# A linear-attention and sign-FFN layer on one core: order of work written out, last batch by tile, batch 1 transposed on TensorE, normalising moved to ScalarE

## The edit

The loop over rounds is replaced on every engine by an order of tasks written out for all batches, with a table of PSUM banks by task and batch; waits that followed from the loop's order are written out with it. Batch 1 is transposed on TensorE from fp32 and split on its way out of PSUM, not by DMA transposes. `norm_y` and all of `norm2` run on ScalarE. Batch 7 has tasks of its own from the group norm on: statistics straight from PSUM, its affine steps on VectorE, the two halves of y and then single tiles of 128 tokens through output projection, layer norm, transposition on TensorE, FFN, sum and store; VectorE also does bias and sum of half of batch 6. Between the last tasks TensorE runs `spin`, products of weights into PSUM that nothing reads. The diff, cut to its core:

```diff
+        BANKS = {
+            ("R0", 0): 6, ("R1", 0): 7, ("V1", 0): 6, ("T0", 1): 7, ("T1", 1): 6, ("V0", 1): 7, ("K0", 1): 6,
+            ("Q0", 1): 7, ("K1", 1): 6, ("Q1", 1): 7, ("V1", 1): 6, ("R0", 1): 7, ("R1", 1): 6, ("K0", 2): 7,
...
+            ("W1", 6): 6, ("F0", 5): 7, ("F1", 5): 6, ("F0", 6): 7, ("F1", 6): 6,
+        }
+        BANKS.update({("Q0", 0): 0, ("Q1", 0): 1, ("K0", 0): 2, ("K1", 0): 3, ("V0", 0): 7, ("T0", 0): 6, ("T1", 0): 7})
+        LAST = B - 1
...
+                for done in (q_ps, k_ps, v_ps):
+                    sp.wait_ge(done, 2 * b - 2)
                 for part, done in enumerate((xh_sb, xl_sb)):
-                    sp.wait_ge(done, b)
...
+            def store_last(t):
+                sp.wait_ge(*LAST_RES[t])
+                sp.dma_start(out_v[LAST][:, t, :], res[LAST % 2][:, t, :]).then_inc(stored[LAST % 2], 16)
...
+            load_x(4); transpose_x(2); load_x(5); transpose_x(3); load_x(6); load_x(7); transpose_x(4)
+            transpose_x(5); transpose_x2(0); transpose_x(6); transpose_x2(1); store(0); load_x1(3); transpose_x(7)
+            transpose_x2(2); load_x1(4); transpose_x2(3); load_x1(5); store(1); store(2); transpose_x2(4)
+            load_x1(6); store(3); transpose_x2(5); store(4); load_x1(7); transpose_x2(6); store(5); store(6)
+            store_last(0); store_last(1); store_last(2); store_last(3)
...
+            def x_transposes(b, half):
+                n = bank(f"T{half}", b, first_xl, 2 * b + half + 1)
+                pe.wait_ge(xn_ok, 2 * b + half + 1)
+                for j in range(2):
+                    for k in range(KC):
+                        mm = pe.transpose(ps[:, n, j * D + k * P:j * D + (k + 1) * P], xn[:, 2 * half + j, chunk(k)], ident)
+                mm.then_inc(xT_ps, 1)
+
+            def last_out(t):
+
+                pe.wait_ge(masked, NT * B)
+                pe.wait_ge(yl_sb, 2 * LAST + t // 2 + 1)
+                i = 0
+                for py, pw in PARTS:
+                    for k in range(KC):
+                        mm = pe.matmul(ps[:, t, 0:D], (yh, yl)[py][:, k, chunk(t)], wo16[:, pw, k, :],
+                                       start=(i == 0), stop=(i == 3 * KC - 1))
+                        i += 1
+                mm.then_inc(wo_ps, 1)
+
+            def last_transposes(t):
+                if t < 2:
+                    pe.wait_ge(gn_st, GN_VAR * B)
+                    pe.wait_ge(y_sb, 2 * B)
+                else:
+                    pe.wait_ge(hi_sb, LAST + t - 1)
+                    pe.wait_ge(lo_sb, LAST + t - 1)
+                pe.wait_ge(*LAST_X2[t])
+                for k in range(KC):
+                    mm = pe.transpose(ps[:, Y + t % 2, chunk(k)], xn2[:, t, chunk(k)], ident)
+                mm.then_inc(x2T_ps, 1)
+
+            def last_ffn(t):
+                pe.wait_ge(x1_sb, NT * LAST + t + 1)
+                pe.wait_ge(hi_sb, LAST + t + 1)
+                pe.wait_ge(lo_sb, LAST + t + 1)
+                i = 0
+                for part in range(2):
+                    for k in range(KC):
+                        mm = pe.matmul(ps[:, t, D:2 * D], x2T[:, part, t, k, :], wsign[:, k, :],
+                                       start=(i == 0), stop=(i == 2 * KC - 1))
+                        i += 1
+                mm.then_inc(ffn_ps, 1)
+
+            def spin(times, n=3):
+
+                pe.wait_ge(masked, NT * B)
+                if n > 3:
+                    pe.wait_ge(y_sb, 2 * B)
+                for _ in range(times):
+                    pe.matmul(ps[:, n, :], w16T[0][:, 0, 0, 0:P], w16T[1][:, 0, :, :].rearrange("p k d -> p (k d)"),
+                              start=True, stop=True, skip_group_check=True)
+
...
+            reach_transpose(); k_transposes(0, 0); scores(0, 0); k_transposes(0, 1); project_v(0, 1); reach_spread()
+            x_transposes(1, 0); x_transposes(1, 1); additions(0); scores(0, 1); project_v(1, 0); project_k(1, 0)
+            project_q(1, 0); project_k(1, 1); project_q(1, 1); project_v(1, 1); outputs(0, 0); scores(1, 0)
+            k_transposes(1, 0); k_transposes(1, 1); outputs(0, 1); project_k(2, 0); additions(1); project_q(2, 0)
...
+            additions(7); scores(7, 1); out_projection(5, 1); ffn(4, 0); ffn(4, 1); outputs(7, 0); outputs(7, 1)
+            spin(3); out_projection(6, 0); head_averages(7, 0); out_projection(6, 1); head_averages(7, 1); spin(14)
+            ffn(5, 0); ffn(5, 1); spin(2); last_out(0); last_out(1); spin(10, Y + 1); last_out(2); last_out(3)
+            spin(3, Y + 1); last_transposes(0); ffn(6, 0); ffn(6, 1); last_transposes(1); last_ffn(0)
+            last_transposes(2); last_transposes(3); last_ffn(1); last_ffn(2); last_ffn(3)
...
+            def second_x_low(half):
+                dve.wait_ge(first_xh, KC + half + 1)
+                dve.tensor_tensor(xT[1][:, 1, two(half), :, :].rearrange("p j k t -> p (j k t)"),
+                                  ps[:, task_bank(f"T{half}", 1), :],
+                                  xT[1][:, 0, two(half), :, :].rearrange("p j k t -> p (j k t)"),
+                                  ALU.subtract).then_inc(first_xl, 1)
...
+            def last_stats(pair):
+
+                if pair == 0:
+                    dve.wait_ge(y_sb, 2 * LAST + 1)
+                    for g in range(KC):
+                        dve.bn_stats(gst_last[:, g, 0, :], y[LAST % 2][:, g, 0:D]).then_inc(gn_st, 1)
+                else:
+                    dve.wait_ge(y_ps, 2 * LAST + 2)
+                    for g in range(KC):
+                        for c in range(2):
+                            ins = dve.bn_stats(gst_last[:, g, 1 + c, :], ps[:, Y + 1, c * D + g * P:c * D + (g + 1) * P])
+                        ins.then_inc(gn_st, 1)
...
+            def last_y_low(p):
+                dve.wait_ge(*LAST_YN[p])
+                dve.wait_ge(yh_sb, 2 * LAST + p + 1)
+                at = slice(p * D, (p + 1) * D)
+                dve.tensor_tensor(yl[:, :, at], yn[:, :, at], yh[:, :, at], ALU.subtract).then_inc(yl_sb, 1)
+
+            def last_residual(t):
+                dve.wait_ge(wo_ps, 2 * LAST + t + 1)
+                if t == 0:
+                    dve.wait_ge(x1_in[LAST % 3], 16 * (LAST // 3 + 1))
+                dve.scalar_tensor_tensor(x1[LAST % 3][:, t, :], ps[:, t, 0:D], out_scale[:, :], x1[LAST % 3][:, t, :],
+                                         ALU.mult, ALU.add, accum_out=sum3[:, t:t + 1]).then_inc(x1_sb, 1)
+
...
+            def last_low(t):
+                dve.wait_ge(hi_sb, LAST + t + 1)
+                if t == 0:
+                    dve.wait_ge(ffn_ps, 2 * LAST)
+                dve.tensor_tensor(x2T[:, 1, t, :, :], ps[:, Y + t % 2, 0:D].rearrange("p (k t) -> p k t", k=KC),
+                                  x2T[:, 0, t, :, :], ALU.subtract).then_inc(lo_sb, 1)
+
+            def last_scale(t):
+                dve.wait_ge(ffn_ps, 2 * LAST + t + 1)
+                if t % 2 == 0:
+                    dve.wait_ge(*RES_6[t // 2])
+                dve.tensor_tensor(f[:, t, :], ps[:, t, D:2 * D], rows_f[:, 0, :], ALU.mult).then_inc(ffn_sb, 1)
+
+            def last_bias(t):
+                dve.wait_ge(ffn_sb, 2 * LAST + t + 1)
+                dve.tensor_tensor(f[:, t, :], f[:, t, :], rows_f[:, 1, :], ALU.add).then_inc(bias_dve, 1)
+
...
+            def last_sum(t):
+                dve.wait_ge(clip_sb, 2 * LAST + t + 1)
+                dve.wait_ge(stored[LAST % 2], 16 * (LAST // 2))
+                dve.tensor_tensor(res[LAST % 2][:, t, :], f[:, t, :], x1[LAST % 3][:, t, :], ALU.add).then_inc(res_dve, 1)
+
...
+            clip(4, 1); gn_variance(7); mean2(6, 0); residual(6, 2); residual(6, 3); mean2(6, 1)
+            last_affine_steps(); variance2(6); last_norm_y(0); scale_ffn(5, 0); last_y_low(0); scale_ffn(5, 1)
+            last_residual(0); last_residual(1); last_mean(0); last_mean(1); x2_low(6); last_y_low(1); clip(5, 0)
+            last_variance(0); clip(5, 1); last_residual(2); last_mean(2); last_shift(0); last_residual(3)
+            last_mean(3); last_variance(1); scale_ffn(6, 0); scale_ffn(6, 1); last_shift(1); last_low(0)
+            last_low(1); dve_bias(6, 1); clip(6, 0); clip(6, 1); dve_sum(6, 0); last_low(2); last_low(3)
+            last_scale(0); last_scale(1); last_bias(0); last_scale(2); last_scale(3); last_bias(2); last_bias(3)
+            last_clip(0); last_clip(1); last_clip(2); last_clip(3); last_sum(0); last_sum(1); last_sum(2)
+            last_sum(3)
...
+            def norm_y(b, g):
+                act.wait_ge(affine, 5 * (b + 1))
+                need(act, yl_sb, 2 * (b - 1) + g + 1)
+                act.activation(yn[:, g, :], y[b % 2][:, g, :], ACT.Identity, bias=gbias[:, g:g + 1],
+                               scale=gscale[:, g:g + 1]).then_inc(yn_sb, 1)
+
             def square_x1(b, j):
-                if not live(b):
-                    return
                 if j % 2 == 0:
                     act.wait_ge(nm2_ok, 2 * b + j // 2 + 1)
```

(110 more changed lines are left out.)

441 lines of the change are left out of this document (209 added, 232 removed), and 10 rows, old and new, of the table BANKS.

## The program it belongs to

```python
def attn(x):                              # x: layernorm of the batch, (L, D)
    q, k, v = (heads(x @ W.T) for W in (Wq, Wk, Wv))
    # per head h and token t:  S = gamma_h * S + k_t v_t^T ;  y_t = q_t S
    y = scan(step, S0, (q, k, v))
    y = (y - mean(y)) * rsqrt(var(y) + EPS)    # group norm: over all tokens and channels of a head
    return (y * gn_weight + gn_bias) @ Wo.T
def ffn(x):                               # w = +1 or -1 by the sign of weights
    return clip((x @ w.T) * scale + bias, -100, 100)
x = x + attn(layernorm(x))
x = x + ffn(layernorm(x))
```

## The kernel as it stood

| what | value |
|---|---|
| time, median of 3 (lowest, highest) | 228.52 us (228.2, 230.94) |
| the profiled execution: time, span | 227.31 us, 224.9 us |
| TensorE busy, share of span | 172.3 us, 77% |
| VectorE | 174.4 us, 78% |
| ScalarE | 121.3 us, 54% |
| GpSimd | 120.8 us, 54% |

### Its profile

The page is one execution under the profiler, slowest core; times in us unless marked ns, Lnnn a source line. Parts: engine busy times, 40 slices in busy tenths (PEclk is TensorE's granted clock), DMA queues, the critical chain, the costliest instruction groups (busy, mean ns, idle before and its releaser), DMA issues. The chain is left out here.

```text
span 224.9 us, 6527 instructions
## 1 busy us (share of the span) xinstructions
PE 172.3 (77%) x2611; PEld 125.2 (56%) x2611; DVE 174.4 (78%) x395; ACT 121.3 (54%) x316; POOL 120.8 (54%) x178
## 2 busy tenths in 40 slices
PE   0478429989999999999999999899998638081140
PEld 0445316756786776777686767667876525061120
DVE  2997145868778989999999999998898894773441
ACT  2496637637739868865794576248346515315000
POOL 2106060335333851967699679239346836947553
PEclk9999957999999999999999999999999976678575
DMA  5973089053332065044449195550406225232422
GB/s 197 355 224 112 3 210 304 10 136 50 36 107 51 19 127 132 14 70 76 122 125 132 55 182 46 98 161 31 83 15 189 50 47 187 48 48 93 95 93 93
DMA packets 47118, 23.75 MB, mean 106 GB/s; under 512 B 32368, under 2 KB 46448, under 8 KB 47088
## 3 DMA queue, kind: packets, MB, share of 16 engines
q1 hardware_dynamic: 47088, 23.34, 43.3%
HBM read 11.27 MB, written 4.19 MB: 69 GB/s over the span
## 5 line engine op out<-in xcount | busy, mean ns | idle before, releaser
L294 PE MATMUL ps<-xT,w16T 128*128 128x512 f16 x192 | 47.9, 388 | 7.3 <-DMA xT<-xt 6.1
L529 DVE TENSOR_TENSOR probs<-ps,sq 128x1024 f32<-128x1024 f32 x32 | 38.3, 1219 | 4.5 <-PE ps L343 4.5
L294 PEld LDWEIGHTS ps<-xT,w16T 128*128 128x128 f16 x192 | 18.1, 101 | 25.9 <-issue 8.7
L1024 POOL TENSOR_TENSOR res<-f,x 128x512 f32<-128x512 f32 x16 | 20.5, 1286 | 20.4 <-DVE f L630 20.4
L873 ACT ACTIVATE unread<-x,nm 128x256 f32<-128x256 f32 x32 | 16.0, 501 | 26.4 <-DVE nm L603 26.4
L411 PE MATMUL ps<-wo,yh 128*128 128x256 f16 x128 | 21.1, 292 | 9.0 <-DVE yl L585 8.6
L427 PE MATMUL ps<-wsign,x2T 128*128 128x256 f16 x128 | 19.1, 305 | 10.2 <-DMA x2T<-x2t 9.8
L1017 POOL TENSOR_TENSOR f<-f,rows_f 128x512 f32<-128x512 f32 x16 | 22.4, 1416 | 5.1 <-DVE f L623 5.1
L315 PE MATMUL ps<-w16T,xT 128*128 128x256 f16 x192 | 23.6, 273 | 0.0
L427 PEld LDWEIGHTS ps<-wsign,x2T 128*128 128x128 f16 x128 | 13.7, 111 | 15.8 <-issue 10.3
L585 DVE TENSOR_TENSOR yl<-yn,yh 128x512 f16<-128x512 f32 x16 | 18.0, 1125 | 3.9 <-POOL yn L993 3.9
(11 more groups left out here) (107 smaller groups left out, 378.2 us busy)
## 6 DMA issues: line engine op xcount, KB each, us to landing
x<-x SPq DMA_DIRECT2D x8, 512.0 KB, 5.1
res_out<-res SPq DMA_DIRECT2D x8, 512.0 KB, 3.2
xs<-x SPq DMA_DIRECT2D x7, 512.0 KB, 3.9
xs<-x SPq DMA_DIRECT2D x2, 256.0 KB, 3.0
dq<-decay_q SPq DMA_DIRECT2D x1, 512.0 KB, 6.1
dk<-decay_k SPq DMA_DIRECT2D x1, 512.0 KB, 7.7
wn<-wq SPq DMA_DIRECT2D x1, 256.0 KB, 3.8
wn<-wk SPq DMA_DIRECT2D x1, 256.0 KB, 4.1
```

The source lines that it names most:

```text
L294: mm = pe.matmul(ps[:, n, :], w16T[m][:, pw, k, chunk(g)], xT[b % 2][:, px, :, k, :], start=(k == 0 and i == 0), stop=(k == KC - 1 and i = ...
L529: dve.tensor_tensor(probs[c][:, :, :, :], ps[:, 0:HG, at:at + D].rearrange("p h (g t) -> p h g t", g=KC), causal.rearrange("p (a e t) -> p ...
L1024: pool.tensor_tensor(res[b % 2][:, two(half), :], f[:, two(half), :], x1[b % 3][:, two(half), :], ALU.add).then_inc(res_ok, 1)
```

## Measured

The kernel now needs 10.2% less time.

| | before | after |
|---|---|---|
| time, median | 229.62 us (4 runs) | 205.8 us (4 runs, 205.62 to 207.12) |
| profiled execution: time, span | 227.31, 224.9 us | 205.72, 203.7 us |
| TensorE busy | 172.3 us, 77% | 175.2 us, 86% |
| VectorE busy | 174.4 us, 78% | 167.5 us, 82% |
| ScalarE busy | 121.3 us, 54% | 139.4 us, 68% |

The ratio is 0.8976, 95% interval 0.8898 to 0.9054: faster. Of 229 us that is 23.4 us (1.8 us either way).

A forecast was written before the change was run, and what follows sets the result against it. TensorE, with VectorE nearly as dense, was taken to bound the middle, and waits the start and end. 228.5 - 5 (start) - 3 (middle) - 10 (end) = 210.5, plus 1 for waits: 211.5 us, 8 in 10 between 204 and 219.

The forecast's parts named there:

- the two places: Stretches where TensorE is not dense: the start (6.12 us wait for batch 1's DMA transposes) and the end (47 us after batch 7's y).
- Batch 1 turned on TensorE is projected from about 27 us: At the start: transposing batch 1 on TensorE lets projection begin about 27 us, not 32.09; 5 us, all on the path.
- Filling the small gaps of the middle: In the dense middle batches: the new order may fill small TensorE gaps, worth 3 us.
- The two steps: Batch 1 turned on TensorE at the start, 5 us, and the small gaps of the middle filled, 3 us.
- Moving the normalising to ScalarE relieves VectorE's subtractions: In the batches: VectorE's subtractions (yl 1125 ns mean) looked stretched beside GpSimd and should shorten; no separate term in the sum.
- The end gets about 10 us shorter, 37 in place of 47: After batch 7's y: tile-wise work, TensorE's own transposes and a kept-up clock take about 37 us, not 47; 10 us less.
- the group-norm chain: At the end, after batch 7's y: the chain stays in the new tail, about 9 us by the timeline.
- VectorE's queue behind batch 6's FFN: At the end: VectorE inherits bias, sum and steps by tile, about 10 us of queue.
- One more microsecond for new waits: Over the whole kernel: 1 us allowed for new waits of the fixed order, raising 210.5 to 211.5 us.
- The other side: Rival: an in-order queue delays yl or x2t 2 us in each of eight batches, giving back 16 us, ending at 227.5.

## Review

### Why the direction and the two places were right, and the size was not

**The outcome.** The kernel went from 229.62 to 205.8 us, ratio 0.8976. The main cause is the end of the last batch: from the last product of batch 7's y to the end of the span it was 48.2 us and is 32.8 us. That is 15.4 of the 21.2 us of the span; the other 5.8 us are gained before that event. This profiled execution began late, as TensorE's first six projections took 2.72 us in place of 1.46, which shifts all that follows by 1.7 to 1.8 us. In an execution of the same order that began as the kernel before did, the event came at 169.16 us and not at 176.66, so the change is worth 7.5 us up to there.

**What the end is made of.** With the ordinary whole-batch end put back and no unread products, and the rest of the change kept, the kernel took 214.5 us (ratio 0.9354), and that end lasted 42.8 us; without the unread products alone the time was 208.7 us (0.9079), and the end lasted 35.6 us. So of the 15.4 us of the profiled executions, 5.4 came from the order (48.2 to 42.8), 7.2 from the new end itself, by tile and with TensorE's own transposes (42.8 to 35.6), and 2.8 from the clock (35.6 to 32.8), if they are taken away in this order. With nothing but the order left the end was 42.2 us, so the first part is the order's own. It works ahead of yl: VectorE no longer does a stretched yl of batch 6 (1.75 us) and a 2.29 us subtraction of batch 5 between batch 7's y and its statistics, and the last yl does not take 2.96 us beside GpSimd's bias. The tiles work behind it: from the last residual add to the end is 14.1 us, against 22.8 before and 23.6 with the ordinary end. Ahead of it they cost a little: yl is whole 15.7 us after y by halves, and 13.5 us in the ordinary end.

**Step by step, as the prediction had it.**

- *Batch 1 turned on TensorE is projected from about 27 us, which gives 5 us, all on the path.* Right. Between executions that began alike its first projection starts at 27.45 us and not at 32.09, 4.6 us sooner. With DMA transposes again the kernel took 211.59 us, 4.0 us more by the ratios (0.9149 against 0.8976). What the step left out is the clock: after the wait for the transposes the first 12 projections took 2.72 us and not 1.48, at a granted clock of 0.53 from 32 to 38 us against 1.00.
- *Filling the small gaps of the middle may give 3 us.* The size came out and the reason did not, which is luck. The two steps were forecast at 8 us and measured at 7.5, so 2.9 are left for the middle. But with the order alone batch 7's y came at 179.0 us, 2.4 us later than before; and with GpSimd's normalising put back into the full order it came 2.3 us later (171.47 against 169.16, with like starts). So most of what the middle gained hangs on the move of the normalising, which the sum had put at nothing.
- *Moving the normalising to ScalarE relieves VectorE's subtractions.* This step failed for yl. With GpSimd normalising again, and nothing of the change but the order, yl took 683 ns in the mean, as after (684), where it had been 1125. With the normalising alone put back on GpSimd the time was 209.72 us, 2.5 us more by ratios whose intervals overlap. The relief came from which instructions coincide; what the move saves is queue time, as yn on GpSimd delayed a bias, and with it a clip on VectorE (1.47 us in place of 0.42) and the last masking. Before, the last x2t began at 207.34 us beside GpSimd's bias (206.10 to 208.58) and ended at 209.65: 1.07 us after GpSimd did, where alone it takes 1.22. The Trainium skill, "SBUF — State Buffer", section "Who interferes with whom", says that a VectorE instruction with two SBUF inputs and a GpSimd instruction that reads SBUF exclude each other, the later waiting for the first to end. The two durations agree with it.
- *The end gets about 10 us shorter, 37 in place of 47.* This is the mis-sized term, and the miss of the time (211.5 forecast) is about this: 15.4 us, 32.8 in place of 48.2. The 47 started at y in SBUF (177.68), 1 us behind the last product. Of the 37 two parts were named, and both were near: the group-norm chain at about 9 us took 8.3 (170.90 to the last affine step at 179.15), and VectorE's queue behind batch 6's FFN at about 10 us took 8.2 (192.84 to 201.0). The other 18 us were not divided; they took 16.4. The old timeline has the chain at 9.2 us (180.31 to 189.50) too, but 3.65 us behind the last product; so the new end saves the delay ahead of the chain more than the chain.
- *One more microsecond for new waits.* There was one at least: VectorE stood 1.48 us for the load of batch 7's x1, issued at 178.28 us, which waits for the last sum of batch 4. The chain that ended last goes through this load and not through the group norm.
- *The other side, an in-order queue that holds back yl or x2t by 2 us in each batch.* It did not come in the full change: VectorE stood 0.1 us in all before the yl of batches 0 to 6 and none before x2t. But the order alone, with DMA transposes for batch 1 and GpSimd's normalising, is only 4.0 us faster than the kernel before (224.54 us, 0.9824). Batch 1 by DMA and GpSimd's normalising cost 4.0 and 2.5 us one by one in the full change, and 10.8 us together with the ordinary end. Whether that is an interaction or the spread of the runs stays open.

### What to carry to other kernels

In a software-pipelined kernel the last batch runs between ever emptier engines, and the waits of its chain count more than the engines' work (TensorE was busy for 17.6 of the 48.2 us before): measure it from one event, the last product of its main stage, to the end, and cut it there (tiles, a transposition where the data is, a store for each tile). Look also at what only stands ahead of the chain in an in-order queue: here two instructions of older batches delayed it by 3.65 us, and the order alone shortened the end by 6.0 us. Divide the whole of a forecast stretch into parts: the two that were named came out within 2 us, and about half of the 37 us stood undivided. Products that keep TensorE's clock up are worth their place only where they end before the data arrives: 32 of them shortened one end by 2.8 us, and 36 in a row, begun at the low clock, ran 1.5 us into the critical wait of another. And before two traces are compared by places, see whether they began alike: here 1.7 us of the place of every later event was decided in the first 17 us.

### What the runs showed of the hardware

- A filler's length is not its count times one duration: ten unread products of 512 columns took 2.32 us and 14 took 3.18 us at full clock (0.23 us each), and 36 that began at a granted clock of 0.53 (193.6 to 196 us, and 1.00 from there) took 9.03 us (0.25 us each).
- The first six projections of 512 columns took 2.72 us in four executions and 1.46 us in four others, from about 14 us on, in kernels whose TensorE does the same up to there; the granted clock of the rows reads 1.00 from 14 to 17 us either way. The difference stayed in all later places.
- Turning one tile of 128 x 256 in fp32 took TensorE 0.38 to 0.41 us, and its split on the way out 0.37 us on ScalarE and 0.41 us on VectorE. From the end of a whole batch's fp16 subtraction to the FFN that reads its DMA transposes was 3.86 us (196.11 to 199.97). The Trainium skill, "VectorE: DVE Perf Modes", section "The three transpose paths", has 390 ns on TensorE against 1309 ns by DMA for 128 x 128 in bf16; these rows agree in direction, for other shapes and types.
- Tiny VectorE instructions are stretched beside GpSimd as well: the same step of two values for each partition (gv) took 0.15 us at the median and 1.24 us in the new kernel at 172.42, beside GpSimd's bias at 172.38 (1.26 us).
